# Where the product of a text's running sums and its decay is computed: GpSimd or VectorE

### What is the reference?

```
p_s = decay ** t ;  p_t = decay ** (T - 1 - t)
y   = p_t * cumsum(p_s * layernorm(h), over t)
h   = h + y @ mix_w.T + mix_b
h   = h + experts(layernorm(h))        # top 2 of 8 experts by logits, each silu(g) * u, 256 hidden
```

### What was edited?

The function text_y moves from the GpSimd's stream to the VectorE's, with the same operands and the same waits. In AT it goes from lead 2, slot 0, to lead 3, slot 14, the slot after the scan's. In the VectorE's slot it stands behind text_sums and ahead of top_index. The mix stays where it is.

```
-          z_T=(3, 11), text_decay=(3, 12), text_sums=(3, 13), text_y=(2, 0),
+          z_T=(3, 11), text_decay=(3, 12), text_sums=(3, 13), text_y=(3, 14),
```

```
# GpSimd's stream
-            def text_y(n):
-                b = n - IMG_CHUNKS
-                pool.wait_ge(W.cum_ok, b + 1)
-                wait(pool, W.mix_ok, n if b > 0 else 0)
-                tt(yT[:, :], cum[:, :], pow_t[:, REV + T_IMG:REV + T], ALU.mult).then_inc(W.y_ok, 1)
...
-                    if due("text_y", i, s):
-                        text_y(chunk_of("text_y", i))
                     if due("norm1", i, s):
```

```
# the VectorE's stream
+            def text_y(n):
+                b = n - IMG_CHUNKS
+                dve.wait_ge(W.cum_ok, b + 1)
+                wait(dve, W.mix_ok, n if b > 0 else 0)
+                V.tensor_tensor(yT[:, :], cum[:, :], pow_t[:, REV + T_IMG:REV + T], ALU.mult).then_inc(W.y_ok, 1)
...
                     if due("text_sums", i, s):
                         text_sums(chunk_of("text_sums", i))
+                    if due("text_y", i, s):
+                        text_y(chunk_of("text_y", i))
                     if due("top_index", i, s):
```

### Where does the old version spend its time?

How to read it: one execution, slowest core, us unless ns; L and a number is a source line. 1 busy time by engine, 2 the same in 40 slices (tenths; PEclk the granted TensorE clock), 3 DMA queues, 4 the chain that set the end, 5 groups by cost and what they waited for, 6 DMA issues and landing times. The chain is left out here.

```text
span 816.8 us, 12791 instructions
## 1 busy us (share of the span) xinstructions
PE 612.9 (75%) x3335; PEld 525.4 (64%) x3335; DVE 426.5 (52%) x1708; ACT 263.5 (32%) x690; POOL 496.3 (61%) x520
## 2 busy tenths in 40 slices
PE   3696735346797988899969987999999869999000
PEld 2686724335686776687858766888887658888000
DVE  4788654553547467357555656535545424445122
ACT  3502122123324343244443423424443224444000
POOL 5602235775737666378776777457777657750674
PEclk9997855556969788798998989889999989999555
DMA  7196000135435433565646564657686668884221
GB/s 148 51 291 156 2 0 19 34 94 178 152 90 158 138 113 116 173 192 161 188 149 192 171 207 134 192 155 220 207 249 219 210 198 268 272 274 149 74 79 59
DMA packets 84597, 125.23 MB, mean 153 GB/s; under 512 B 15044, under 2 KB 57792, under 8 KB 84526
## 3 DMA queue, kind: packets, MB, share of 16 engines
q1 hardware_dynamic: 72526, 101.66, 40.7%
q0 software_dynamic: 11520, 22.35, 9.5%
q10 hardware_dynamic: 480, 0.41, 0.4%
HBM read 84.25 MB, written 43.25 MB: 156 GB/s over the span
## 5 line engine op out<-in xcount | busy, mean ns | idle before, releaser
L587 PE MATMUL gu<-space,wts 128*128 128x256 f32 x912 | 250.8, 416 | 2.6 <-DVE space L1476 2.6
L1048 POOL DMA_INDIRECT gat<-ybuf,ypos x180 | 177.6, 986 | 91.7 <-issue 55.0
L1476 DVE SCALAR_TENSOR_TENSOR space<-gu,wts,space 128x256 f32<-128x256 f32 x228 | 108.7, 482 | 236.6 <-ACT space L912 167.6
L1034 POOL DMA_INDIRECT xbuf<-x,pos x180 | 184.0, 1022 | 68.3 <-issue 60.5
L912 ACT ACTIVATE space<-gu,wts 128x256 f32<-128x256 f32 x228 | 108.8, 479 | 312.6 <-PE gu L587 309.4
L587 PEld LDWEIGHTS gu<-space,wts 128*128 128x128 f32 x912 | 178.2, 209 | 26.0 <-DVE space L1476 3.5
L587 PEld LDWEIGHTS dn<-wts,space 128*128 128x128 f32 x912 | 127.7, 203 | 13.3 <-DVE space L1476 6.0
L587 PE MATMUL dn<-wts,space 128*128 128x128 f32 x912 | 128.9, 287 | 3.8 <-DVE space L1476 3.5
L966 POOL TENSOR_TENSOR rs<-ve,nhalf 128x4 f32<-128x4 f32 (+2 forms) x39 | 40.1, 1027 | 63.2 <-DVE ve L1281 44.8
L765 PE MATMUL xTp<-cst,space 128*128 128x128 f32 x228 | 51.7, 311 | 27.0 <-DMA space<-xbuf 25.2
L765 PEld LDWEIGHTS xTp<-cst,space 128*128 128x128 f32 x228 | 26.1, 152 | 41.0 <-DMA space<-xbuf 27.8
(11 more groups left out here) (198 smaller groups left out, 809.0 us busy)
## 6 DMA issues: line engine op xcount, KB each, us to landing
wts<-wall SPq DMA_DIRECT2D x114, 386.0 KB
space<-xbuf SPq DMA_DIRECT2D x114, 128.0 KB, 2.9
ybuf<-space SPq DMA_DIRECT2D x114, 128.0 KB, 2.0
xbuf<-zero_rows SPq DMA_DIRECT2D x4, 1024.0 KB, 10.6
xt<-in_txt_dram SPq DMA_DIRECT2D x16, 256.0 KB, 3.3
xbuf<-zero_rows SPq DMA_DIRECT2D x32, 128.0 KB, 2.0
out_dram<-gat SPq DMA_DIRECT2D x16, 256.0 KB
xbuf<-x,pos POOLq DMA_INDIRECT x180
```

The costliest lines, as they stand in the source:

```text
L587: return nc.tensor.matmul(o, l, r, start=a, stop=z_)
L1034: nc.gpsimd.indirect_dma_start(out=xbuf, out_offset=bass.IndirectOffsetOnAxis(pos[0:p, c:c + 1], 0), in_=x2[n % NX2][0:p, m // 2 * D:(m // ...
L1048: nc.gpsimd.indirect_dma_start(out=gat[b][0:p, (k * W4 + j) * D:(k * W4 + j + 1) * D], out_offset=None, in_=ybuf[g], in_offset=bass.Indire ...
L1476: V.scalar_tensor_tensor(hid[q % 4], gu_ps[q % 3][:, SLOT:2 * SLOT], wts[k % NW][:, W_B + HT + t:W_B + HT + t + 1], sil[q % 3], ALU.add, A ...
```

### What were the times without the change?

| | us |
|---|---|
| median of 3 runs | 819.15 (815.98 to 820.34) |
| the profiled execution | 818.6 |
| its span, first to last instruction | 816.8 |
| busy TensorE / weight loads | 612.9 / 525.4 |
| busy VectorE | 426.5 |
| busy ScalarE | 263.5 |
| busy GpSimd | 496.3 |
| TensorE's mean granted clock | 0.827 of 2.4 GHz |

### Faster or slower?

Faster: a run takes 1.1% less time than it did.

The changed kernel takes 807.72 us in the median of 16 runs (800.79 to 815.41), the kernel before 816.07 in as many (812.13 to 820.34). The ratio is 0.9887, 95% interval 0.9862 to 0.9911: about 9.2 us faster. The prediction had the direction, but 3.8 us of gain. Its time, 814.8, is 7.1 us off: 2.5 are the basis (it started from the profiled execution's 818.6, the median is 816.07) and 4.6 the gain (the medians lie 8.4 us apart). So the prediction was wrong in size.

The account below looks back on a forecast made before the run. TensorE was taken to set the pace from 206 to 567 us, with some 28 us of waits as the change's field. Gains of 4.0 + 3.3 less 3.1 + 0.4 made 3.8 us, so 818.6 to 814.8 us, range 808.5 to 821.5.

Parts of the forecast that it names:

- The product's own price: Sixteen products leave GpSimd at 1.264 us each, 20.2 us, and cost the VectorE 0.69 us each, 11.0 us.
- The holds: Nine VectorE instructions held until yT ends on GpSimd: 9.4 us returned to the VectorE, 3.3 us gained on TensorE.
- TensorE's direct waits for yT: Five TensorE waits for the product before the mix, 6.9 us in all, of which 4.0 us would be gained.
- The losses: Product delays mask and hidden product on the VectorE by 0.7 us: TensorE loses 3.1 us, plus 0.4 us unplaced.
- Longer transfers beside the scan: GpSimd transfers issued during the scan lengthen, up to 0.65 us per iteration, 10 us; taken as costing nothing.
- Gains less losses: On TensorE, 4.0 direct plus 3.3 through the VectorE, less 3.1 and 0.4: 3.8 us earlier.
- GpSimd: Its 20.2 us less work was taken as worth nothing, since it mostly only waits longer; at most 1.3 us.
- The opening: Start of the last group of expert tiles, at 660.3 us before, expected near 656.5.
- Rival 1, the clock: All three low-clock stretches beside yT waits vanish, worth 8.5 us, giving 806.3 us; chance 0.22.
- The port rule: Two-SBUF-input VectorE and SBUF-reading GpSimd instructions exclude each other; by it a 1.03 us power could hold the moved product.

Follow-up runs that it names:

- pool_early: Kernel before with the product still on GpSimd but moved to lead 3, slot 14, one slot behind the scan; ratio 1.003 to the kernel before.
- spare_read: Changed kernel plus a 512-column product on GpSimd at lead 2, slot 0, that nobody reads; ratio 1.0011 to the kernel before.
- read_lag7: spare_read with the combines 7 slots instead of 3 behind their last gather; ratio 0.9894 to the kernel before.
- pow_lag7: spare_pow with the combines 7 slots instead of 3 behind their last gather; ratio 0.985 to the kernel before.
- spare_dve: Kernel before plus a second product, read by nobody, on the VectorE at lead 3, slot 14; ratio 1.0043 to the kernel before.
- spare_pow: Changed kernel plus a spare 6-column power on GpSimd at lead 2, slot 0, 21.2 us in all; ratio 0.9989 to the kernel before.
- r_after: The changed kernel run again with no edit, beside the other runs; ratio 0.9898 to the kernel before.
- pow_double: spare_pow with the spare power widened to 14 columns, 2.57 us each; ratio 1.0094 to the kernel before.

### Why was the prediction wrong in size?

- **The product's own price: right.** 0.685 us on the VectorE, 0.69 was taken; GpSimd 20.7 us less, 20.2 was said.
- **The holds: right as a mechanism.** All nine are gone; pool_early and spare_read bring holds back by choice. They were 10.0 us in the trace, not 9.4: the held gather product took 1.43 us where 0.34 is usual, 1.1 too long and not 0.5. Their worth for the time is not resolved: 3.6 us by read_lag7 against pow_lag7, with 5 each way.
- **TensorE's direct waits for yT: gone,** as said. The next late is rank, need_i and mask, as listed.
- **The losses: consistent.** 3.1 + 0.4 = 3.5 us against spare_dve's 3.5 (0.4 to 6.5).
- **Longer transfers beside the scan: come, and cost nothing that shows.** With the product right behind the scan, GpSimd's longest transfers there take 1.98 us, where they took 1.66; GpSimd is 20.7 us less busy all the same.
- **Gains less losses: 3.8 us, perhaps too much.** spare_pow is the change with GpSimd's time put back: 0.9 us faster than before (1.9 slower to 3.7 faster). 3.8 lies just outside; if it is too much, the term left out is larger still.
- **GpSimd: the step that failed.** "I take nothing; the most is 1.3." The runs show a price instead: 7.4 us for 21 us of GpSimd's time (spare_pow against r_after, between 3 and 12), 16 us for 41 (pow_double). The gain came out 5.4 us above the sum, and this term covers that. It was argued from GpSimd's own idle time, which asks whether GpSimd has room on average. Two kinds of waits behind it were given no weight: the VectorE's combine, with a fixed place in the order, stands for gathers, 14.0 us in six places in the kernel before; and ScalarE stands for the second norm, 11.2 us in five places. The prediction saw one of the six (the 5.7 us wait for rank at 424) and gave 0.5 us of it to the hold on the combine; the combine had waited 3.1 us for a gather just before. But it waits 3.0 us there in the changed kernel too, so this place doesn't carry the gain. By which of the two ways the change's own gain goes stays open.
- **The opening** moved from 660.3 to 653.6, with the tail behind it of the same length: by 6.7 us where 3.8 was said.
- **Rival 1, the clock,** gave nearly the right time for a reason that its test speaks against: it named stretches beside yT waits. The profile after has twelve low stretches before 600 us, 105.6 us in all, where before had thirteen and 95.3. One execution says little there. Over all executions the clock does differ: 0.827 in the mean of r_after's six, 0.822 in the 23 of the kernel before beside them. With the 4.6 us for 0.01 found below, an estimate is that 2 of the 6.4 us between their mean times go with the clock. Whether the clock is cause or company of the shorter waits stays open.
- **The port rule.** The rule of the Trainium skill (SBUF — State Buffer, Who interferes with whom) that the prediction weighed agrees with the trace for the 512-column instructions as read there. Beside the spare powers of 6 and 14 columns nothing was held (13 and 23 two-input instructions begun inside), so the rule has no say in spare_pow's loss.

### What carries over to other kernels?

Work on an engine with 40% idle time can still cost more than a third of its length, where other engines' instructions with a fixed place in the order stand for what that engine delivers late; so before giving freed time a worth of nothing, look up who waits for the engine's last product, transfers included. Test it from the other side: put a spare instruction of the same length back, once one that touches memory as the old one did and once one that doesn't, and double it. And where such a wait is found, try moving the consumer a few slots down in its own engine's order: here SUM_LAG 3 to 7, one number, took 6 us off the kernel before and brought the changed one to 0.983. It moves the consumer's own work as well as its waits (some 2.3 us for the combine shown above), so the gain alone doesn't tell which of them it was.

### What did the runs show of the hardware?

A GpSimd product of 512 columns read from SBUF held VectorE instructions with two SBUF inputs until it ended. All four that began inside spare_read's products of 1.08 us were held, and one may have begun before it: `seen` in pool_early 0.45 us before, 1.75 us long for 0.17. A small one with a single input was held too: `ve` in the kernel before, 1.40 us for 0.17. GpSimd's powers of 6 or 14 columns, 1.33 and 2.57 us long, held none of the 36 that began in them. So it isn't the length that decides; whether it is the columns read or the operation was not tried apart. In the kernel before `hit` and `mask` began 0.9 and 0.6 us before the product, with an exponential of GpSimd still between, and were held to the product's end; the recorded starts don't say since when.

The spread between executions of one kernel goes with the clock: over the changed kernel's 16 runs the time falls with the mean granted clock, from 813.29 us at 0.814 over 808.11 at 0.830 to 800.79 at 0.841, about 4.6 us for 0.01 (correlation -0.93). These 12.5 us are more than the change's whole gain, so two single executions can't show it.
